# Output matmuls of the delta layer: one head per matmul, or two

**Profile.** How to read it: one execution, slowest core, us unless ns; L and a number is a source line. 1 busy time by engine, 2 the same in 40 slices (tenths; PEclk the granted TensorE clock), 3 DMA queues, 4 the chain that set the end, 5 groups by cost and what they waited for, 6 DMA issues and landing times.

```text
span 1345.0 us, 32167 instructions
## 1 busy us (share of the span) xinstructions
PE 1183.5 (88%) x13844; PEld 746.0 (55%) x13844; DVE 762.1 (57%) x1590; ACT 542.9 (40%) x945; POOL 333.9 (25%) x433
## 2 busy tenths in 40 slices
PE   7988999989889999999979566777767699999998
PEld 5654222322222225668454455555655699999997
DVE  4466999779879901332559984588546721121221
ACT  2214778667667773221665633322102211111111
POOL 3224100465730304001131501265201240001000
PEclk9989999989889999997859666555556799999999
DMA  9872211200300014100000000000005369988882
GB/s 334 225 181 93 83 33 34 53 27 24 72 22 22 29 34 175 61 0 1 0 3 0 2 3 3 4 4 4 5 4 180 116 239 397 342 292 295 295 302 76
DMA packets 71112, 136.91 MB, mean 102 GB/s; under 512 B 9337, under 2 KB 44988, under 8 KB 65084
## 3 DMA queue, kind: packets, MB, share of 16 engines
q1 hardware_dynamic: 67100, 122.50, 27.2%
q0 software_dynamic: 3872, 12.37, 2.5%
HBM read 108.53 MB, written 27.17 MB: 101 GB/s over the span
## 4 chain that ended last, share of the span: by engine, by line
PE 72%; DVE 11%; issue 6%; POOL 4%; ACT 4%; DMA 3%; SPq 0%; POOLq 0%; DVEq 0%; ACTq 0%
PE ps L1637 12%; PE ps L1276 7%; PE ps L1289 7%; PE ps L1650 6%; PE ps L1217 5%; PE ps L1339 4%; PE ps L1350 4%; PE ps L1385 3%; PE ps L1229 3%; PE ps L1489 2%; PE ps L1526 2%; PE ps L1559 2%; DVE arena L1692 2%; PE ps L1435 1%; PE ps L1612 1%
## 5 line engine op out<-in xcount | busy, mean ns | idle before, releaser
L1692 DVE TENSOR_REDUCE arena<-ps 128x1 f32<-128x512 f32 x512 | 327.0, 684 | 58.3 <-PE ps L1217 55.9
L957 ACT ACTIVATE arena<-ps 128x1024 f32<-128x1024 f32 x256 | 247.9, 1021 | 74.6 <-PE ps L1276 74.4
L1637 PEld LDWEIGHTS ps<-arena 128*128 128x128 f32 x1472 | 167.8, 192 | 3.0 <-issue 1.3
L1637 PE MATMUL ps<-arena 128*128 128x128 f32 x1472 | 168.2, 274 | 1.4 <-issue 0.9
L1289 PE MATMUL ps<-arena 128*32 128x512 f32 x1024 | 138.3, 612 | 0.6 <-ACT arena L957 0.6
L1276 PE MATMUL ps<-arena 98*128 98x512 bf16 (+1 forms) x512 | 136.8, 388 | 0.8 <-ACT arena L957 0.5
L1217 PE MATMUL ps<-arena 64*128 64x512 bf16 (+2 forms) x512 | 117.9, 394 | 8.9 <-DMA arena<-q_rest 5.1
L1144 ACT ACTIVATE arena<-ps 128x256 f32<-128x256 f32 x92 | 35.3, 383 | 204.7 <-PE ps L1637 204.7
L1217 PEld LDWEIGHTS ps<-arena 64*128 64x128 bf16 (+2 forms) x512 | 29.0, 93 | 159.8 <-DVE arena L1692 132.2
L2094 DVE TENSOR_TENSOR arena<-ps,arena 128x256 f32<-128x256 f32 x92 | 39.0, 424 | 137.7 <-ACT arena L1144 137.7
L699 POOL TENSOR_TENSOR rstd<-var_eps,minus_half 128x1 f32<-128x1 f32 x64 | 38.6, 604 | 247.1 <-DVE var_eps L1678 247.1
(11 more groups left out here) (248 smaller groups left out, 1681.0 us busy)
## 6 DMA issues: line engine op xcount, KB each, us to landing
arena<-in_ew SPq DMA_DIRECT2D x23, 2048.0 KB, 9.0
arena<-in_ew SPq DMA_DIRECT2D x23, 1024.0 KB, 11.4
arena<-in_x_t SPq DMA_DIRECT2D x4, 2048.0 KB, 13.9
xs_dram<-arena POOLq DMA_DIRECT2D x1, 5911.0 KB, 20.5
arena<-xs_dram SPq DMA_DIRECT2D x1, 4626.0 KB, 24.0
q_main<-arena SPq DMA_DIRECT2D x8, 512.0 KB, 6.2
arena<-q_main SPq DMA_DIRECT2D x8, 512.0 KB, 7.1
av_dram<-arena SPq DMA_DIRECT2D x16, 256.0 KB, 2.0
```

The costliest lines, as they stand in the source:

```text
L957: act.activation(prob[:, n % 2, 2 * g:2 * g + 2, :], ps[:, 2 * g:2 * g + 2, :], ACT.Exp, scale=DH ** -0.5).then_inc(exp_out, 1)
L1637: mm = pe.matmul(ps[:, m, (2 * half + i) * ET:(2 * half + i + 1) * ET], ew1[:, slot, c, col:col + P], xst[:, t % 2, c, :], start=(c == 0), ...
L1692: dve.tensor_reduce(mxq[:, m % 2, half, qt, c:c + 1], ps[:, bank, :], AX.X, ALU.max).then_inc(max_out, 1)
```

**Old kernel.**

| what | value |
|---|---|
| time, median of 3 runs | 1346.25 us (1345.13 to 1347.05) |
| the profiled execution's time, its span | 1347.01 us, 1345.0 us |
| TensorE matmul busy over the span | 88% |
| VectorE, ScalarE busy over the span | 57%, 40% |
| 959 to 1021 us, the output stage: granted clock | 0.50 |
| one swap matmul pass, L1553, 256 columns | 620 ns |
| one output matmul pass, L1559, 16 columns | 210 ns |
| one pass of the serial pass, L1526, 64 columns | 310 ns |
| one VectorE square, one sum by head (L2004, L2005) | 424 ns, 420 ns |

**Reference program.**

```python
def step(state, inp):
    q_t, k_t, v_t, a_t, b_t = inp
    state = a_t[..., None, None] * state
    stored = jnp.einsum('bhij,bhj->bhi', state, k_t)
    delta = b_t[..., None] * (v_t - stored)
    state = state + jnp.einsum('bhi,bhj->bhij', delta, k_t)
    o_t = jnp.einsum('bhij,bhj->bhi', state, q_t)
    return (state, o_t)
_, outs = jax.lax.scan(step, state0, (qT, kT, vT, aT, bT))
out = jnp.moveaxis(outs, 0, 1)
var = jnp.mean(out * out, axis=-1, keepdims=True)
out = out * jax.lax.rsqrt(var + 1e-06) * rms_w
out = out.reshape(b, s, E)
gate = jax.nn.silu(x @ Wgate)
return out * gate @ Wout
```

**Patch.** Two neighbouring heads share one matmul: their blocks of `p_blk` are laid side by side as 64 columns of weights, and both heads' 32 columns of `u_tok` are streamed. The result has 64 rows: the first 32 are right for the even head's 16 columns, the other 32 for the odd head's, and the other halves are not used. So a sequence's result takes 64 partitions, two sequences share a bank, a tile takes two banks and the four banks hold two tiles. The swap matrix is widened to 64 columns so that each of the 4 swap matmuls writes both halves. The copies to `o_tok` pick the wanted columns: two copies of 32 partitions by 128 elements for each sequence, those of sequences 0 to 2 on ScalarE, those of sequence 3 on VectorE, ahead of its square of the tile.

```diff
-        swap, at = view(at, [P])
+        swap, at = view(at, [64])
...
+        def pair_outputs(t, b):
+            return ps[64 * (b % 2):64 * (b % 2) + 64, 2 * (t % 2) + b // 2, 0:D]
+
+        def take_outputs(eng, t, bs):
+            eng.wait_ge(o_mm, t + 1)
+            for b in bs:
+                for h in range(2):
+                    src = pair_outputs(t, b)[32 * h:32 * h + 32].rearrange("p (a e x) -> p a e x", a=8, e=2)[:, :, h]
+                    dst = o_tok[32 * b:32 * b + 32, t, :].rearrange("p (a e x) -> p a e x", a=8, e=2)[:, :, h]
+                    ins = eng.tensor_copy(dst, src) if eng is nc.vector else eng.copy(dst, src)
+            ins.then_inc(o_dve if eng is nc.vector else o_out, 1)
...
                 for t in range(NT):
-                    act.wait_ge(o_mm, t + 1)
-                    act.copy(o_tok[:, t, :], ps[:, t % 4, 0:D]).then_inc(o_out, 1)
+                    take_outputs(act, t, (0, 1, 2))
...
-                    if t >= 4:
-                        pe.wait_ge(o_out, t - 3)
+                    if t >= 2:
+                        pe.wait_ge(o_out, t - 1)
+                        pe.wait_ge(o_dve, t - 1)
                     for b in range(B):
                         r = slice(32 * b, 32 * b + 32)
-                        pe.matmul(ps[r, t % 4, 0:D], swap[r, r], comb_qs[r, t, :].rearrange("p (r e x) -> p e r x", r=4, e=2),
-                                  start=True, stop=False, skip_group_check=True)
-                    for h in range(NH):
-                        x = 64 * (h % 8 // 2) + 32 * (h // 8) + DH * (h % 2)
+                        pe.matmul(pair_outputs(t, b), swap[r, :],
+                                  comb_qs[r, t, :].rearrange("p (r e x) -> p e r x", r=4, e=2), start=True, stop=False, skip_group_check=True)
+                    for pair in range(NH // 2):
+                        x = 64 * (pair % 4) + 32 * (pair // 4)
                         for b in range(B):
                             r = slice(32 * b, 32 * b + 32)
-                            mm = pe.matmul(ps[r, t % 4, DH * h:DH * h + DH], p_blk[r, NH * t + h].rearrange("p a i -> p (a i)"),
-                                           u_tok[r, t, x:x + DH], start=False, stop=True, skip_group_check=True)
+                            mm = pe.matmul(pair_outputs(t, b)[:, 32 * pair:32 * pair + 32],
+                                           p_blk[r, NH * t + 2 * pair:NH * t + 2 * pair + 2].rearrange("p h a i -> p (h a i)"),
+                                           u_tok[r, t, x:x + 32], start=False, stop=True, skip_group_check=True)
                     mm.then_inc(o_mm, 1)
...
                     for t in tiles:
+                        take_outputs(dve, t, (3,))
                         dve.wait_ge(o_out, t + 1)
+                        dve.wait_ge(o_dve, t + 1)
                         step(dve.tensor_tensor(o_sq, o_tok[:, t, :], o_tok[:, t, :], ALU.mult))
```

More of the change, by code:

```diff
@@ L372, in build @@
         r_mm = [sem("r_mm0"), sem("r_mm1")]
+        o_dve = sem("o_dve")
         xo_ok = [sem("xo_ok0"), sem("xo_ok1")]
@@ L2108, in delta_constants @@
     cols = [half == np.arange(2)[None], np.tile(np.eye(DH).reshape(1, -1), (P, 1)), half == c[:, :32] // DH,
-            (p // 32 == c // 32) & ((p + DH) % 32 == c % 32)]
+            (p + DH) % 32 == c[:, :64] % 32]
     cols += [p % NH == 8 * hh + c // DH for hh in range(2)] + [p // NH == np.arange(8)[None]]
```

**Outcome.** Faster: a run takes 0.88% less time than it did.

With two heads per matmul the kernel takes 1335.53 us, the median of 4 runs (1331.27 to 1337.82), against 1346.13 us before (4 runs, 1345.13 to 1347.05). The ratio is 0.9912 with a 95% interval of 0.9886 to 0.9938: 10.6 us less by the medians. The profiled execution of after took 1337.82 us, its span is 1335.8 us.

A forecast was written before the change was run, and what follows sets the result against it. TensorE was taken to set the output stage's pace: 22 us less from the tiles, minus 6 for a stop at the half and 1.4 for the last copies, about 15 less, so 1331 us, 8 in 10 between 1322 and 1341.

The forecast's parts named there:

- the tile's sum: Output stage on TensorE: short passes 1.0 us, swaps 0.85, gap 0.66, so 2.5 us a tile and 22 us less.
- The pace of the short passes: TensorE, output stage: passes overlap and come every 15 ns whatever their columns; 64 of twice the columns take 1.0 us.
- The stop's share: TensorE's 1.25 us "issue" gap once a tile goes by the number of instructions and falls to 0.66 us.
- The swaps: TensorE's swap matmuls in each tile of the output stage: 0.85 us a tile after the change, against 0.86 before.
- way to slower: Output stage: sequences sharing 64 columns can't overlap, a tile stays at 4 us, time 1354 us; chance of slower 0.07.
- The stop at the half: TensorE, with room for two tiles, stands about 6 us while VectorE is away for 7.4 plus about 3 us.
- The tail: End of the output stage: the last tile's small copies add 1.4 us.
- What follows the stage: The work after the output stage: moves up unchanged, with no gain or loss of its own.

**Why the prediction was right in its time and wrong in two terms.**

The forecast was 1331 us in a range of 1322 to 1341; 1335.53 us was measured. The time came out within the range partly by luck, as two errors in the tile's sum cancelled.

**The main cause.** The change makes the output stage 14.1 us shorter because TensorE no longer runs out of instructions in it. Before, a tile took 3.9 us, of which 1.25 was a stop in which TensorE waited for nothing that the profile shows, and some 2.65 work. After, it takes 2.56 us, all of it work. So the matmuls themselves hardly got shorter; the stop went. Four things carry that it is the instruction stream (a pass is one of the two records that each float32 matmul leaves, a swap one of the four matmuls that open a tile):

- Before, the stop didn't stand at one place of the tile. TensorE's timeline shows how many short passes were left at each restart before the next tile's swaps began:

```profile
965.17 0.29 PE L1559 MATMUL ps<-arena 32*32 32x16 f32 x3 [0.84 <-issue]
...
968.74 0.34 PE L1559 MATMUL ps<-arena 32*32 32x16 f32 x11 [0.80 <-issue]
...
972.31 0.45 PE L1559 MATMUL ps<-arena 32*32 32x16 f32 x18 [0.87 <-issue]
...
976.42 0.56 PE L1559 MATMUL ps<-arena 32*32 32x16 f32 x27 [1.47 <-issue]
```

  3, 11, 18, 27: about 8 more each time (one or two more passes of a tile start among the swaps). A tile has 136 passes, so the stop comes every 128, and with one weight load a pass that is 256 instructions. The page "Advanced Engine Details and Errata" of the Trainium skill, section "ISA Cache", gives a line of 16 KB, 256 instructions; the count between the stops agrees with it.
- The DMA view's queue of kind "instruction" moved this in the stage before (958 to 1022 us) and after (961 to 1010 us), packets, MB, share:

```profile
q8 instruction: 17, 0.28, 1.6%
```

```profile
q8 instruction: 10, 0.16, 1.6%
```

  The first is 16 KB a packet. The 16 x 136 x 2 = 4,352 instructions of the stage before are 17 lines of 256; the 16 x 72 x 2 = 2,304 of after are 9, and 10 packets were moved.
- Before, each of the 15 restarts came 1.2 to 1.6 us after such a packet had landed. The packet ahead of the restart at 968.74, for one, went from 966.40 to 967.36 us.
- With half of the matmuls left out of the kernel before, 36 a tile, the restarts still came 3.6 to 4.0 us apart and 127 passes apart, in other places of the tile.

A line of 256 instructions came every 3.6 to 4.3 us before. The changed kernel uses one up in 2.56 x 128/72 = 4.55 us, and its matmuls show no idle time on "issue" in the stage. The transfer itself is not what lasts so long: 1.6% of 16 engines' 64 us for 17 packets is about 1.0 us a packet. The rest of the interval lies between a restart and the start of the next packet (1.2 to 1.9 us), and between its landing and the next restart. What happens there stays open, as no run changed the way the instructions are fetched.

**That fewer matmuls, and not the new layout, bring the gain** held: with the matmuls split again, 68 a tile on the new layout, the kernel took 1356.01 us, 20.5 us more than with 36. There the passes on wide weights were slow enough to hide the deliveries, so the loss was longer work (4.27 us a tile) and not the old stop.

**The pace of the short passes** was the step that failed. The forecast read "a pass every 15 ns though one lasts 210" as a rate of issue that would also hold for the new passes, and so had 1.0 us for 64 of them. They took 1.65 us, 25.8 ns each. The pace goes mainly by the width of the weights: with 32-wide weights on the same columns 64 passes took 1.01 us, while with 64-wide weights and 16 streamed columns in place of 32 a pass still took 26.4 ns. The page "TensorE: Matmul & The Clock Gate" of the Trainium skill, section "LDWEIGHTS (loading the stationary operand)", counts a weight load by its columns, P/1.2 ns, from which an estimate for 64 columns is 53 ns. The runs agree that the columns of the weights count, but passes came 26 ns apart at the lower clock, less than that estimate for each; the loads overlap, as each was recorded at 222 ns.

**The stop's share** failed the other way. The forecast scaled it by the number of instructions, 1.25 x 72/136 = 0.66 us a tile; it went to nothing, because a stop is what is left when a delivery lasts longer than the work it feeds, and not a toll on each instruction. With half of the matmuls left out and 32 columns streamed, a delivery still took 3.4 to 3.6 us at a granted clock of 1.00 while the work shrank, and the stops grew to about 1.4 us. The two errors, 0.65 us too little work and 0.66 us too much stop, cancelled by luck: 2.5 us a tile were forecast, 2.56 measured, and the tiles gave back 21.6 us of a forecast 22.

**The swaps** were close: 0.85 us forecast with the shared columns, 0.91 measured. The forecast's way to slower, that two sequences on the same 64 columns can't overlap and a tile stays at 4 us, did not happen. Sharing and the rest of the layout were not free either: with 32-wide weights a tile took 2.07 us on shared columns and 1.70 in quarters of its own, 0.16 of the difference in the short passes and 0.21 in the swaps.

**The stop at the half** was right in cause and near in size: about 6 us forecast, 6.3 measured, though the forecast's own terms (7.4 and 3 us of VectorE's work, less two tiles of 2.5) give 5.4. TensorE has room for two tiles only and VectorE, which copies the fourth sequence, is away with the norm of eight tiles. With that copy on ScalarE, 0.96 us was left of it and the kernel took 1330.84 us.

**The tail** too: 1.4 us forecast for the last tile's small copies, 1.2 measured. Six copies took 1.60 us (1.7 forecast), VectorE's two 0.60 (0.5). The timeline of ScalarE:

```profile
967.31 1.60 ACT L435 COPY arena<-ps 32x128 f32<-32x128 f32 x6 [0.96 <-PE ps L1574]
969.87 1.60 ACT L435 COPY arena<-ps 32x128 f32<-32x128 f32 x6 [0.96 <-PE ps L1574]
```

ScalarE still idles 0.96 us a tile, so the copies cost nothing but at the ends of the halves.

**What follows the stage** was taken to move up unchanged. From the last gating to the end of the span it took 314.1 us before and 315.5 after, and ahead of the first swap the profile of after is 3.4 us longer. The granted clock has a part in both: from 820 to 830 us it was 1.00 before and 0.50 after, and behind the stage it stood at 0.50 for about 17 us before and 20 after. Stretches that no edit touched vary by more than that from kernel to kernel (the first swap starts between 953.1 and 961.9 us). The stage itself gave back 14.1 us of the forecast 15, so most of the 4.5 us between forecast and measurement lies outside it; no run shows that the change caused it.

**What to carry to other kernels.**

Where TensorE runs hundreds of tiny matmuls, count what runs between its unexplained stops: if it is the same number of instructions each time, and the stop drifts through the tiles, the instruction stream is likely the limit, and the gain from fewer instructions ends as soon as the work of one delivery lasts as long as the delivery. Merging heads by widening the weights nearly doubled the time of a pass here (13.4 to 25.8 ns, shared columns included), and so hardly lowered the work; it paid only for the stop it removed. And when an engine with long work of its own takes over a part of draining a buffer, look at what that engine does at the next phase change: two tiles of room did not cover 7.4 us of norm.

**What the runs showed of the hardware.**

- TensorE's instructions came in portions of 256 at intervals of 3.4 to 4.3 us in this stage, about 60 to 75 instructions a microsecond. At a granted clock of 1.00 the restarts were 3.4 to 3.6 us apart, at 0.50 with the same number of matmuls 3.6 to 4.0. After the serial pass over the chunks there was a stock: before the change the first stop came after 269 passes, and after 268 with half of the matmuls and 32 streamed columns, some two portions in; with half of the matmuls and 16 streamed columns it came after 395, some three in.
- Float32 passes on 32 rows, at a granted clock of 0.50: one every 13.3 ns with 32-wide weights in quarters of their own, 16 ns with 32-wide weights on shared columns, 26 ns with 64-wide weights, and hardly any difference between 16 and 32 streamed columns (26.4 and 25.8 ns with 64-wide weights, 13.4 and 13.3 with 32-wide ones).
- The granted clock did not follow how busy TensorE looks. It stayed at 0.50 (1.2 GHz) in the changed kernel, busy for 22.00 of 22.00 us, and with the matmuls split, busy for 30.00 of 30.00, but it rose to 1.00 (2.4 GHz) within the first tiles where half of the matmuls streamed 32 columns through 32-wide weights. With 16 columns in their place it was 1.00 from 960.6 to 962.4 us and 0.50 again from 966 on, and with 32-wide weights in the changed kernel it was 0.95 from 957.3 to 960. The windows of the kernel with half of the matmuls and 32 columns (stretch, its length, busy us of TensorE, its weight loads and three more engines, granted clock, DMA share, GB/s):

```profile
957.50:961.00 3.50, 3.50 (x148) 2.67 (x152) 1.69 (x4) 0.37 (x1) 0.00 (x0) 0.50 0.02 5
961.00:963.30 2.30, 2.30 (x115) 1.72 (x107) 0.85 (x2) 0.75 (x2) 0.00 (x0) 0.62 0.03 7
963.30:966.00 2.70, 2.12 (x152) 1.75 (x142) 1.66 (x4) 0.70 (x2) 0.00 (x0) 1.00 0.02 6
```

  Why it rose there and not in the wide forms stays open. It also means that the 34 us by which the kernels with half of the matmuls are faster than before are not the price of the matmuls alone.
